# Attention on one core: the values products of a step stand between its two pairs of scores

**Profiler page.** One profiled execution on the slowest core, in us unless ns is written; L12 is line 12 of the kernel. 1 busy time (PEld: TensorE's weight loads), 2 busy tenths in 40 slices (PEclk: granted clock), 3 DMA queues, 4 the chain that ended last, 5 costly groups with the idle time before them and its releaser, 6 DMA issues. The chain is left out here.

```text
span 1046.2 us, 22862 instructions
## 1 busy us (share of the span) xinstructions
PE 933.4 (89%) x6753; PEld 566.1 (54%) x6754; DVE 783.3 (75%) x2045; ACT 578.5 (55%) x898; POOL 306.0 (29%) x445
## 2 busy tenths in 40 slices
PE   6599999989999899999848799999999997599992
PEld 4223333333333333332226588887887875499992
DVE  5688989878888788998834577768778756447775
ACT  4403677666677576777825554654645642166660
POOL 5401222212222122222324333343432430402434
PEclk9655999989999899999969999999999998799997
DMA  4510011000111111105020400000110000232220
GB/s 154 216 64 33 31 32 34 31 30 16 33 34 34 35 33 34 34 2 171 1 63 11 171 1 31 12 22 13 68 61 1 21 21 1 81 75 71 71 56 28
DMA packets 31722, 50.51 MB, mean 48 GB/s; under 512 B 7608, under 2 KB 21304, under 8 KB 31232
## 3 DMA queue, kind: packets, MB, share of 16 engines
q1 hardware_dynamic: 28768, 42.38, 12.5%
q0 software_dynamic: 2848, 6.79, 1.9%
HBM read 33.69 MB, written 15.19 MB: 47 GB/s over the span
## 5 line engine op out<-in xcount | busy, mean ns | idle before, releaser
L709 DVE TENSOR_REDUCE block_max<-ps_ring 128x1 f32<-128x512 f32 (+2 forms) x576 | 363.7, 684 | 52.7 <-PE ps_ring L582 49.2
L695 ACT ACTIVATE probs<-ps_score 128x1024 f32<-128x1024 f32 (+3 forms) x384 | 288.6, 814 | 186.1 <-PE ps_score L598 186.1
L582 PE MATMUL ps_ring<-k_rows,q_rows 51*128 51x128 bf16 (+2 forms) x1280 | 211.6, 281 | 2.4 <-DVE block_max L709 0.7
L563 POOL TENSOR_SCALAR_AFFINE_SELECT probs<-probs 128x256 f32<-128x256 f32 x256 | 104.9, 416 | 368.4 <-ACT probs L695 364.8
L582 PEld LDWEIGHTS ps_ring<-k_rows,q_rows 51*128 51x128 bf16 x1280 | 84.0, 99 | 170.8 <-DVE block_max L709 130.4
L598 PE MATMUL ps_score<-q_rows,k_rows 53*128 53x512 bf16 (+3 forms) x768 | 152.4, 338 | 18.0 <-ACT probs L695 10.5
L614 PE MATMUL ps_out<-probs,v_quad 128*16 128x512 f32 (+3 forms) x1536 | 166.3, 506 | 1.1 <-POOL probs L563 0.5
L1161 PE MATMUL ps_pair<-x_t,upper_parts 128*128 128x512 f32 x288 | 98.1, 429 | 8.9 <-DVE x_t L1405 5.2
L1611 PE MATMUL expert_ps_z<-expert_x_t,expert_gate_w 128*128 128x128 f32 x624 | 81.7, 278 | 0.4 <-ACT expert_x_t L1653 0.4
L598 PEld LDWEIGHTS ps_score<-q_rows,k_rows 53*128 53x128 bf16 x768 | 50.8, 95 | 56.1 <-ACT probs L695 37.3
L1611 PEld LDWEIGHTS expert_ps_z<-expert_x_t,expert_gate_w 128*128 128x128 f32 x624 | 77.1, 195 | 0.9 <-ACT expert_x_t L1653 0.7
(11 more groups left out here) (182 smaller groups left out, 1289.0 us busy)
## 6 DMA issues: line engine op xcount, KB each, us to landing
qk_parts<-probs SPq DMA_DIRECT2D x8, 768.0 KB, 5.7
sb_e<-in_e SPq DMA_DIRECT2D x2, 2048.0 KB, 10.7
expert_rows<-slots SPq DMA_DIRECT2D x31, 129.0 KB, 2.1
q_rows<-qk_parts SPq DMA_DIRECT2D x32, 96.0 KB
k_rows<-qk_parts SPq DMA_DIRECT2D x32, 96.0 KB
q_rows<-qk_parts SPq DMA_DIRECT2D x32, 64.0 KB
k_rows<-qk_parts SPq DMA_DIRECT2D x32, 64.0 KB
q_rows<-shift SPq DMA_DIRECT2D x128, 2.0 KB
```

Of the source, the lines that this page charges most:

```text
L563: pool.affine_select(out=tile, in_=tile, compare_op=ALU.is_ge, fill=0.0, base=0, pattern=[[0, 2], [1, P]], channel_multiplier=-1).then_inc ...
L582: last = pe.matmul(ps_ring[:, bank, m * width:(m + 1) * width], rows.query(u, j, MAX_ROWS, slice(qb * P, (qb + 1) * P)), rows.key(u, j, MA ...
L695: act.activation(probs[:, s % (LAG + 1), 2 * pair:2 * pair + 2, span(s):GROUP], ps_score[:, 2 * pair:2 * pair + 2, span(s):GROUP], ACT.Exp ...
L709: dve.tensor_reduce(out, ps_ring[:, bank, :].rearrange("p (m k) -> p m k", k=width), axis=AX.X, op=ALU.max).then_inc(ring_free, 1)
```

**Old kernel.**

- time, median of 3 runs (lowest to highest): 1046.11 us (1044.91 to 1046.68)
- profiled execution: its own time, its span: 1047.92 us, 1046.2 us
- TensorE products busy, share of the span: 933.4 us, 89%
- VectorE busy: 783.3 us, 75%
- ScalarE busy: 578.5 us, 55%
- GpSimd busy: 306.0 us, 29%
- maxima out of the ring, VectorE (line 709): 576 times, 684 ns each, 52.7 us idle before them
- exponentials, ScalarE (line 695): 384 times, 814 ns each, 186.1 us idle before them
- values products, TensorE (line 614): 1536 records, 506 ns each
- granted clock of TensorE, mean: 0.931 of full speed

**Task.**

```python
q, k, v = jnp.split(x @ W_qkv.T, 3, axis=-1)        # then (b, h, s, 8)
scores = jnp.einsum('bhqd,bhkd->bhqk', q, k) * scale
scores = scores - slopes * rel
scores = jnp.where(causal_mask, jnp.finfo(scores.dtype).min, scores)
weights = jax.nn.softmax(scores, axis=-1)
out = jnp.einsum('bhqk,bhkd->bhqd', weights, v)
...
x = _layernorm(x + out @ W_o.T)
```

**Modification.** In `body` of TensorE's program the values products move ahead of the second pair's scores and of the fill that follows them. Nothing is added or left out, and the programs of the other engines stay as they are.

```diff
                     qk(i, u, s, 0)
                     for use in maxima[0:1]:
                         fill(i, u, use)
-                    qk(i, u, s, 1)
-                    for use in maxima[1:2]:
-                        fill(i, u, use)
                     if s >= LAG:
                         pv(i, u, s - LAG)
                     elif not known(i, 0):
                         pv(i - 1, u - 1, NSTEPS + s - LAG)
+                    qk(i, u, s, 1)
+                    for use in maxima[1:2]:
+                        fill(i, u, use)
                     for use in uses[len(maxima[:2]):]:
                         fill(i, u, use)
```

**Predicted.** VectorE and TensorE, coupled through three banks, were taken as the bound; costs of 1.9 us less 1.0 gain, about 0.9 us in 16 iterations, 14 us, gave 1060, rounded to 1059 us, range 1038 to 1078.

**Outcome.** Change in run time: +2.1%.

The changed kernel took 1067.34 us, the median of 4 runs (1064.97 to 1075.54), against 1046.26 us of the kernel before (4 runs, 1044.91 to 1046.68): a ratio of 1.0211, 95% interval 1.0181 to 1.0241. It is slower by 21 us. The profiled execution took 1064.97 us with a span of 1063.2 us, so the two traces account for 17 us.

What follows compares the result with a forecast made beforehand.

Steps and rivals of the forecast that it cites:

- Which engine decides: In the attention, VectorE and TensorE both near their limits: what the order does to feeding VectorE's ring of three banks decides.
- The gain, 1.0 us an iteration: At the second pair's scores: the second exponential no longer queues behind the first, so TensorE's wait, about 1 us an iteration, goes.
- The gap between fills, 0.7 us in five wide steps: Values products and a pair of scores between two fills: VectorE gaps of 0.1 to 0.2 us each, 0.7 us an iteration.
- The copy, 0.7 us: Values products opening a row of blocks come earlier, ScalarE's copy of the sums later: an estimated 0.7 us more wait.
- The masked steps, 0.5 us: In three masked steps TensorE changes between half and full rows oftener: an estimated 0.5 us.
- The sum: Over 16 iterations of the attention: 1.9 us of costs less 1.0 gained, about 0.9 us each, 14 us in all.

**Why the prediction was right in its sum and wrong in its parts.**

**Main cause.** The changed order made the kernel 21 us slower, and the largest single cause is the copy of the attention's sums on ScalarE. It stands behind the second exponential of a step, which the change makes later, while the values products that need the bank freed by the copy come earlier. TensorE's wait for it went from 0.4 to 6.0 us, and VectorE, which otherwise takes its maxima without a break in that part of an iteration, lost 0.42 us in each iteration at that place. With the copy put earlier on ScalarE and the changed order kept, the ratio to the kernel before fell from 1.0211 to 1.0058. With the order of before and a copy made late it rose to 1.0213, though that copy was waited for longer (8.6 us) and part of that loss is a stretch of half clock. The second cause is the fill that now comes behind the values products: with this fill alone moved the ratio was 1.0031, with the scores alone moved 1.011, so the two together cost more than the sum of each alone, and the traces place only a part of this surplus. With both causes taken away, both fills ahead of the values products and the copy early, and only the second scores left behind, the kernel took 1047.55 us against 1046.66 us before.

**Which engine decides: right.** The prediction said that what decides is how TensorE feeds VectorE through the ring of three banks, not the wait for exponentials. VectorE's wait ahead of its maxima grew by 14.9 us (52.7 to 67.6), and TensorE's wait for exponentials shrank by 7.1 us (10.5 to 3.4) while the time rose.

**The gain, 1.0 us an iteration: this term failed.** The prediction expected that spreading the two pairs of scores takes away the wait for exponentials. It read the wait from the weight loads, 4.5 us in a little over four iterations, while the score products themselves waited 1.0 us there, about 0.2 us an iteration. One step gained in VectorE's feeding, step 9 of the steps 0 to 11, with 0.31 us, and 0.21 us of this comes also when the fill alone is moved and the scores stay. So most of it is not the exponentials' wait: before, VectorE ran dry for 0.27 us there, in step 9, and with either half of the change it no longer does.

**The gap between fills, 0.7 us in five wide steps: this term failed.** The prediction expected VectorE to run dry in the wide steps because values products and a pair of scores now stand between two fills. Beside step 2, where the copy is waited for, the unmasked steps lost 0.09 us (step 8) and 0.14 us (step 10) and nothing in the others: VectorE ran through 18 maxima without a break, so the three banks held enough work for the longer gap. The mechanism showed in one step only, step 6, told of below.

**The copy, 0.7 us: right in mechanism, too large for the steady iterations and short of the end.** The prediction expected the values products that open a row of blocks to wait longer for the copy of the sums. Step 2, where one of the two copies of an iteration is waited for, lost 0.42 us; 0.30 us of it came back with the copy put early. The other copy, ahead of step 6, was waited for only in the last two iterations, 1.1 us each time. These iterations, where the fills run out, were not in the sum: the attention's last copy moved 2.6 us more than its last transpose of maxima, and with the copy put early it came 4.5 us sooner against that transpose. The granted clock differs there too (0.95 before, 0.91 in the changed kernel, 1.00 with the copy early), so how much of this is the wait alone is not shown.

**The masked steps, 0.5 us: about the right size, by luck, and mostly for the wrong reason.** In steps 4, 5 and 6 fills have a mask product ahead of them. The prediction put a loss there, an estimate with no row under it, down to more changes of TensorE between products of half and of full rows. The changed order has two more of them in steps 4 and 5 each (eight for six) and none more in step 6. Steps 4 and 5 lost 0.10 us each, and they lose it when the scores alone are moved and not when the fill alone is, which adds no such change there. That fits a cost of such changes; a weight load behind such a change, from a mask product to a fill's product of half rows, shows a gap of 0.23 us. The Trainium skill, "TensorEngine Tiling (Array Packing)", section "Key Properties", says that a change of the tiling mode drains TensorE. These rows agree with it in direction, but no run here takes a change away by itself. The other 0.38 us, in step 6, have another source: the second fill comes behind values products and scores, just where VectorE has nothing waiting, and VectorE stood idle for 1.26 us. With the fill alone moved step 6 lost 0.28 us, with the scores alone nothing. With the order of before in the three masked steps the loss moved on to step 7, 0.39 us, and the ratio of 1.0166 (1.0109 to 1.0223) is not clear of the changed kernel's 1.0211.

**The sum.** Forecast were 0.9 us an iteration and 1059 us, in a range of 1038 to 1078; the traces show 0.94 us an iteration and the time was 1067 us. So the agreement per iteration is luck, from errors that cancel: 0.7 too much gain against 0.5 too much for the gaps and 0.3 too much for the copy. What is missing up to 1067 us is the attention's end and the edges of the iterations' loop, and that the runs of the changed kernel differ: the profiled one took 1064.97 us, the slowest 1075.54 us. In the fastest the mean granted clock was 0.924, in the slowest 0.917; which stretch ran slower there no trace of that execution tells.

**What to carry to other kernels.**

Before a product is moved in one engine's program, look at what the other engines have in their programs behind the work it feeds: here moving scores by 1 us put a copy of 0.6 us, queued behind their exponential, on the path of the next values products. Place such a copy ahead of work whose results it does not need, as early as its data are there. Where an engine is fed through a small ring, compare its start times item by item between two kernels: they show in which step the time is lost, and a wait of the weight loads may only have changed its name.

**What the runs showed of the hardware.**

At the edge of the iterations' loop TensorE stands about 3 us with nothing in the profile to wait for (2.81 us, up to 344.70 us, in the kernel before; 2.81 us, up to 350.18 us, in the kernel before with the copy of the sums put late on ScalarE), and its granted clock then is half, 1.2 GHz, for some time. How long that lasts differs. Windows of the kernel before: busy us of each engine with number of records, granted clock, DMA share, GB/s.

```profile
346.00:353.00 7.00, 7.00 (x62) 2.63 (x58) 4.89 (x9) 4.55 (x9) 2.44 (x6) 0.57 0.20 68
353.00:373.00 20.00, 19.75 (x166) 6.74 (x162) 17.24 (x33) 13.78 (x18) 3.40 (x9) 1.00 0.02 8
```

And of the kernel with the late copy:

```profile
350.00:360.00 10.00, 9.29 (x74) 4.15 (x78) 5.79 (x10) 5.64 (x9) 2.51 (x7) 0.50 0.22 74
360.00:391.00 31.00, 30.75 (x198) 9.60 (x191) 19.75 (x36) 15.04 (x20) 4.55 (x12) 0.68 0.02 4
391.00:401.00 10.00, 9.21 (x92) 3.74 (x88) 8.83 (x17) 6.31 (x11) 3.12 (x8) 1.00 0.21 72
```

In the first the full clock, 2.4 GHz, is back by 353 us; in the second it stays away far into the second window, though TensorE was busy for 30.75 of its 31 us. The trace has half clock up to 380.0 us. The iteration that this falls into, from one joining of VectorE's maxima to the next, took 35.44 us (362.71 to 398.15 us), where its neighbours without such a stretch take 27.64 us. So the 17.3 us at half clock in it cost 7.8 us, and part of what that kernel lost is this and not the copy's wait. Why the clock came back so late there stays open.
